# Sandwich kernel, local attention: key copy moved to ScalarE, paired values moved to DMA, the projection ahead of the scores, feed-forward banks alternating by group

### Which function is being tuned?

```python
def _layer(x, wqkv, qs, ksc, wo, lg, lb, w1, b1, w2, b2):      # DEPTH = 2 layers
    h = shift_token(x)                       # half of the features come from the token before
    q, k, v = split(h @ wqkv)                # 8 heads of 64
    q = l2norm(q) * qs; k = l2norm(k) * ksc
    q, k = rotary_xpos(q, k)
    o = local_attention(q, k, v)             # windows of 64 keys: own window and the one before
    x = x + o @ wo
    h = layernorm(shift_token(x)) * lg + lb
    a, g = split(h @ w1 + b1)                # 2 x 341
    return x + (a * gelu(g)) @ w2 + b2
```

### Which lines change?

In the attention the copy of the keys goes from VectorE to ScalarE, behind the copy of q. ScalarE no longer writes the paired values (two copies per tile): SyncE issues two DMAs from `v` to `v_pair` instead. TensorE does the output projection ahead of the scores instead of behind them. On ScalarE the exponential of the second half goes behind the copies of the turned probabilities, and the copy of the weighed values goes ahead of that of q. In the feed-forward part the bank pair of a chunk is (group + chunk) % 2 instead of chunk % 2, so the first chunk no longer takes the bank of the previous group's last chunk, and VectorE adds a group's result behind `f_gate_2` and `f_scale_next` instead of ahead of them.

```diff
+            def pair_v(l, n):                                  # SyncE
+                m = l * NT + n
+                i, b = n // 8, n % 8
+                sp.wait_ge(v_sb, m + 1)
+                sp.dma_start(v_pair[0:64, i % 2 * 8 + b, :, :], v[0:64, m % 4, :, :]).then_inc(pair_in[m % 4], 16)
+                sp.dma_start(v_pair[64:P, (i + 1) % 2 * 8 + b, :, :], v[64:P, m % 4, :, :]).then_inc(pair_in[m % 4], 16)
...
+                for n in range(NT):
+                    pair_v(l, n)
                 for g in range(NG):
                     shift_half(l, g)
...
                     pe.wait_ge(pT_sb, 2 * m + 2)
-                    pe.wait_ge(v_sb, 3 * m + 3)
+                    pe.wait_ge(v_sb, m + 1)
+                    pe.wait_ge(pair_in[m % 4], 32 * (m // 4 + 1))
...
                 pipeline(NT, [(qk, 1), (turn_p_0, 4), (turn_p_1, 4), (values, 1), (attend, 4), (turn_qk, 2),
-                              (shift_h, 0), (score, 2), (project, 4)])
+                              (shift_h, 0), (project, 4), (score, 2)])
...
                     for c, (at, size) in enumerate(HC):
-                        pe.wait_ge(hid_sb, 3 * m + (c - 1 if c else 0))
+                        pe.wait_ge(hid_sb, max(0, 3 * m + c - 1))
                         for bank, col in ((F_A, at), (F_G, HID + at)):
-                            mm = pe.matmul(ps[0:size, bank + c % 2, :], w1[:, col:col + size], fT,
+                            mm = pe.matmul(ps[0:size, bank + (m + c) % 2, :], w1[:, col:col + size], fT,
...
-                def pair_v(n):
...
-                    act.copy(v_pair[0:64, i % 2 * 8 + b, :, :], heads_of(slice(0, 64))).then_inc(v_sb, 1)
-                    act.copy(v_pair[64:128, (i + 1) % 2 * 8 + b, :, :], heads_of(slice(64, P))).then_inc(v_sb, 1)
...
+                def copy_k(n):
+                    m = l * NT + n
+                    i, b = n // 8, n % 8
+                    act.wait_ge(qkT_ps, m + 1)
+                    act.wait_ge(scored, max(0, m - 7))
+                    act.copy(kT[:, b, :, :, i % 2, :],
+                             ps[:, T_QK + 1, :].rearrange("p (c a k) -> p c a k", c=LP, a=2)).then_inc(k_sb, 1)
...
-                pipeline(NT, [(copy_raw_q, 1), (exps_1, 3), (copy_raw_k, 1), (copy_pT_0, 4), (copy_pT_1, 4), (copy_v, 1),
-                              (pair_v, 1), (square, 1), (copy_q, 2), (copy_hT, 0), (copy_oT, 4), (rnorms, 1),
+                pipeline(NT, [(copy_raw_q, 1), (copy_raw_k, 1), (copy_pT_0, 4), (copy_pT_1, 4), (exps_1, 3), (copy_v, 1),
+                              (square, 1), (copy_oT, 4), (copy_q, 2), (copy_k, 2), (copy_hT, 0), (rnorms, 1),
                               (exps_0, 2)])
...
-                pipeline(NT, [(residual, 5), (f_first, 4), (unit_length, 2), (cosines, 1), (reciprocals, 3), (copy_k, 2),
-                              (norm_squares, 1), (softmax_shift_0, 2), (softmax_shift_1, 2)])
+                pipeline(NT, [(residual, 5), (f_first, 4), (unit_length, 2), (cosines, 1), (reciprocals, 3), (norm_squares, 1), (softmax_shift_0, 2), (softmax_shift_1, 2)])
...
-                pipeline(NG, [(f_gate_0, 2), (f_centre_next, 0), (f_gate_1, 2), (f_variance_next, 0), (f_result, 3),
-                              (f_gate_2, 2), (f_scale_next, 0)])
+                pipeline(NG, [(f_gate_0, 2), (f_centre_next, 0), (f_gate_1, 2), (f_variance_next, 0),
+                              (f_gate_2, 2), (f_scale_next, 0), (f_result, 3)])
```

More of the change, by code:

```diff
@@ L536, in local_transformer @@
         F_T, F_A, F_G, F_Y = 1, 2, 4, 6
+        pair_in = [sem(f"pair_in{n}") for n in range(4)]
         moved = [sem(f"moved{n}") for n in range(RING)]
@@ L703, in values @@
                     pe.wait_ge(hT_sb, m + 1)
-                    pe.wait_ge(v_sb, 3 * m)
+                    pe.wait_ge(v_sb, m)
                     pe.matmul(ps[:, T_V, :], hT[:, :], wqkv[:, 2 * INNER:3 * INNER], start=True, stop=True)\
@@ L934, in f_gelu @@
                         act.wait_ge(fa_ps, 3 * m + c + 1)
-                        act.wait_ge(hid_sb, 3 * m + (c - 1 if c else 0))
-                        act.activation(gate[0:size, c % 2, :], ps[0:size, F_G + c % 2, :], ACT.Gelu,
+                        act.wait_ge(hid_sb, max(0, 3 * m + c - 1))
+                        act.activation(gate[0:size, (m + c) % 2, :], ps[0:size, F_G + (m + c) % 2, :], ACT.Gelu,
                                        bias=b1g[0:size, c:c + 1]).then_inc(gelu_sb, 1)
@@ L995, in unit_length @@
                         .then_inc(united, 1)
[L997 to L1003, removed]
                 def softmax_shift(n, r):
@@ L1074, in f_gate @@
                         dve.wait_ge(fy_ps, max(0, m - 1))
-                        dve.scalar_tensor_tensor(out=hidden(m, c)[0:size, :], in0=ps[0:size, F_A + c % 2, :],
-                                                 scalar=b1a[0:size, c:c + 1], in1=gate[0:size, c % 2, :],
+                        dve.scalar_tensor_tensor(out=hidden(m, c)[0:size, :], in0=ps[0:size, F_A + (m + c) % 2, :],
+                                                 scalar=b1a[0:size, c:c + 1], in1=gate[0:size, (m + c) % 2, :],
                                                  op0=ALU.add, op1=ALU.mult).then_inc(hid_sb, 1)
```

### What did one profiled run look like?

How to read it: one execution, slowest core, us unless ns; L and a number is a source line. 1 busy time by engine, 2 the same in 40 slices (tenths; PEclk the granted TensorE clock), 3 DMA queues, 4 the chain that set the end, 5 groups by cost and what they waited for, 6 DMA issues and landing times. The chain is left out here.

```text
span 1637.6 us, 35511 instructions
## 1 busy us (share of the span) xinstructions
PE 1223.1 (75%) x11434; PEld 878.0 (54%) x11434; DVE 1146.8 (70%) x2848; ACT 958.8 (59%) x2343; POOL 856.2 (52%) x886
## 2 busy tenths in 40 slices
PE   5888884899999878799999987852213577788890
PEld 3666662566666645466666664531011466677880
DVE  3676763899999856489999986647777775683043
ACT  3666663788888733478888863334444556654340
POOL 4676766777776622377776762232113214541655
PEclk9898986999999989999999999976555788879995
DMA  2000002000000001000000000020030324325651
GB/s 62 2 2 2 2 2 64 2 5 5 5 2 2 2 13 33 15 2 5 6 4 2 2 1 14 4 66 12 26 104 18 110 76 135 117 84 182 212 167 51
DMA packets 67082, 66.39 MB, mean 41 GB/s; under 512 B 18157, under 2 KB 46935, under 8 KB 66903
## 3 DMA queue, kind: packets, MB, share of 16 engines
q1 hardware_dynamic: 62807, 55.73, 11.0%
q0 software_dynamic: 4096, 8.40, 1.6%
HBM read 46.10 MB, written 15.93 MB: 38 GB/s over the span
## 5 line engine op out<-in xcount | busy, mean ns | idle before, releaser
L632 POOL TENSOR_TENSOR lt_t_sin<-lt_raw,lt_rot 128x512 f32<-128x512 f32 x128 | 161.9, 1285 | 168.6 <-ACT lt_raw L834 157.1
L1744 ACT ACTIVATE re_add<-re_link 128x8 f32<-128x8 f32 x512 | 111.2, 217 | 164.5 <-DVE re_link L1938 159.2
L1938 DVE TENSOR_TENSOR_SCAN re_link<-re_mul,re_add 128x24 f32<-128x24 f32 x512 | 107.2, 209 | 74.7 <-ACT re_add L1744 42.2
L641 POOL TENSOR_TENSOR lt_t_cos<-lt_t_cos,lt_t_sin 128x1024 f32<-128x1024 f32 x64 | 151.2, 2363 | 0.6
L1542 PE MATMUL ps<-re_xgT,re_ring 128*128 128x128 f32 x736 | 115.7, 308 | 37.2 <-ACT re_xgT L1725 22.6
L647 POOL TENSOR_TENSOR lt_prob<-lt_prob,lt_rden 128x512 f32<-128x512 f32 x128 | 133.2, 1042 | 19.3 <-DVE lt_rden L1028 19.3
L862 ACT ACTIVATE lt_prob<-lt_prob 128x512 f32<-128x512 f32 x128 | 80.7, 631 | 88.3 <-DVE lt_prob L1012 88.3
L698 PE MATMUL ps<-lt_wqkv,lt_hT 128*128 128x512 f32 x256 | 123.9, 607 | 9.4 <-ACT lt_hT L827 5.9
L1542 PEld LDWEIGHTS ps<-re_xgT,re_ring 128*128 128x128 f32 x736 | 103.3, 217 | 48.3 <-issue 47.9
L1447 POOL DMA_INDIRECT re_xg_hbm<-re_tok,re_slots x64 | 64.4, 1006 | 95.0 <-DVE re_slots L2129 77.4
L801 PE MATMUL ps<-lt_raw,lt_w 128*128 128x512 f32 (+1 forms) x192 | 92.7, 634 | 25.6 <-DVE lt_hid L1075 11.6
(11 more groups left out here) (277 smaller groups left out, 3480.2 us busy)
## 6 DMA issues: line engine op xcount, KB each, us to landing
re_ring<-re_pack_hbm SPq DMA_DIRECT2D x92, 256.0 KB, 2.7
re_res_hbm<-re_res SPq DMA_DIRECT2D x20, 256.0 KB, 3.3
lt_older<-A SPq DMA_DIRECT2D x16, 127.0 KB
re_pack_hbm<-re_late SPq DMA_DIRECT2D x1, 2032.0 KB
X<-L_attn_x_dram SPq DMA_DIRECT2D x3, 512.0 KB
lt_wqkv<-L_ffn_wqkv_dram SPq DMA_DIRECT2D x2, 768.0 KB, 7.7
out_dram<-X SPq DMA_DIRECT2D x3, 512.0 KB, 3.5
re_xg_hbm<-re_xg SPq DMA_DIRECT2D x1, 1472.0 KB, 13.1
```

The costliest lines, as they stand in the source:

```text
L632: pool.tensor_tensor(t[:, :, :, to], u[:, :, :, frm], r[:, :, to].unsqueeze(2).to_broadcast([P, 2, LH, half]), ALU.mult)\
L641: pool.tensor_tensor(t, t, t_sin[:, :], ALU.add).then_inc(roped, 1)
L1744: act.activation(add[:, i % 2, t + 1, :, H_], link[:, i % 2, t, :, A_], ACT.Tanh).then_inc(h_sb, 1)
L1938: dve.tensor_tensor_scan(row[0], row[1], row[2], 0.0, ALU.mult, ALU.add).then_inc(linked, 1)
```

### What were the times without the change?

| what | value |
|---|---|
| time, median of 3 runs | 1635.03 us (1631.65 to 1635.84) |
| profiled execution, its own time | 1639.57 us |
| its span | 1637.6 us |
| two attention stretches, 300 to 585 and 700 to 975 us | granted TensorE clock 1.00 in both |
| PE, DVE, ACT, POOL busy in 300 to 585 us | 262.53, 253.30, 227.42, 199.92 us |
| two feed-forward stretches, 606 to 665 and 995 to 1060 us | PE busy 49.82 and 53.51 us, granted clock 1.00 and 0.95 |

### What was expected?

The prediction took an attention loop through TensorE, VectorE and ScalarE, and TensorE's own work in the feed-forward part, as bounds: 1635 + 7 - 21 = 1621 us, between 1602 and 1636 us.

### Did it help?

The kernel now needs 0.54% less time.

The changed kernel takes 1624.52 us (median of 7 runs, 1623.44 to 1628.44) against 1634.61 us before (7 runs, 1629.42 to 1635.96): a ratio of 0.9946, 95% interval 0.9932 to 0.9961, so 10 us less.

A forecast was written before the change was run, and what follows sets the result against it.

The forecast's parts named there:

- The feed-forward term: Feed-forward groups: up projection follows down projection at once, 10.11 us become about 8.6; 14 x 1.53 = 21 us less.
- The step: Attention tile: projection between shift and scores, TensorE waits at second turning; loop 9.4 us, 62 tiles lose about 0.1 each, +7 us.
- three of its terms: Attention loop sum of 9.4 us: reads 2.80, second turning 0.44, projection 1.0 and masks about 0.5 us.
- the way to be slower: Attention: ScalarE's queue of square, weighed values, q and k holds each score back another 0.4 us; 25 us, about 1646; slower 0.13.

### Why was the prediction right, and which term was too small?

The forecast was 1621 us, from a gain of 21 us in the feed-forward part and a loss of 7 us in the attention; the kernel takes 1624.5 us, 10 us less than before. The two parts measured alone were -24 and +16 us, so each was larger than forecast, by 3 and by 9 us, and the errors partly cancel: that the total came within 4 us of the forecast is in part luck. The direction of both parts and their mechanisms were right.

**The main cause is the order of VectorE's queue in the feed-forward part.** Before, the add of a group's result stood ahead of the last gate and waited for the down projection, so the next up projection waited 1.53 us for that gate:

```profile
619.30 0.69 DVE L1092 TENSOR_TENSOR Y<-ps,lt_ab 128x512 f32<-128x512 f32 x1 [2.08 <-PE ps L811]
619.90 0.74 DVE L1075 SCALAR_TENSOR_TENSOR lt_hid<-ps,lt_b1a,lt_gate 85x512 f32<-85x512 f32 x1
...
620.79 5.47 PE L801 MATMUL ps<-lt_raw,lt_w 128*128 128x512 f32 x12 [1.53 <-DVE lt_hid L1075]
```

With only the result put behind the gate and the scale, the kernel took 1610.4 us instead of 1634.3, and a group 8.35 us instead of 10.11. With the whole feed-forward part it took 1610.3 us, so the alternating banks added nothing measurable. Alone they gave 1617.8 us and a group of 8.80 us. The prediction gave the gain to both edits together and did not see that one of them is enough.

**The feed-forward term was right, by an exchange of small errors.** The prediction took the wait of 1.53 us in each of 14 turns, 21 us. The trace before has it only 12 times, six per layer; in front of the second group of a layer the wait is 1.21 us, and 1.00 us of it stays in the changed kernel. On the other hand each of the six turns gained 1.76 us: 1.53 for the wait, about 0.16 because the next up projection also overlaps the end of the down projection, and 0.07 because its second matmul follows its first after 0.43 us and not, as behind the wait, after 0.50. So a group came to 8.35 us and not to the forecast 8.6. Six turns of 1.76 and 0.59 between the last two results are 11.2 us per layer, 22.3 us together; with the entry, the traces show 23.4 us, and the part alone measured 24 us.

**The attention loses, as forecast, but twice as much.** The step said: the projection, hidden behind VectorE's reads before, now stands between shift and scores, TensorE idles at the second turning instead, and the loop is 9.4 us instead of 9.32. The wait is there, 0.60 us per tile, but the loop is 9.53 us. The forecast added the loop up from its stages to 9.4 us, and three of its terms were too small: the second turning starts 0.14 us after VectorE's last read ends (461.78 to 461.92), not 0.06 us; the turning takes 0.47 us start to start, not 0.44; projection and masks 1.52 us, not 1.5. These are 0.13 us together, more than the 0.1 us the forecast had for the whole loss; the other terms came as forecast. The loss of 0.21 us holds for about 56 steady tiles, 12 us, and not for 62.

**The rest of the attention's loss was not in the sum:** the last four intervals between residuals take 32.2 us instead of 29.5 in layer 1 and 32.1 instead of 30.8 in layer 2, where TensorE's granted clock fell (last section). These 2.7 and 1.3 us and the 12 us of the steady tiles are the 16 us by which the attention came out longer: the attention part alone measured 1651.1 us against 1635.0, where 7 us more had been forecast.

**That the place of the projection is what costs is shown by putting it back:** with everything else as changed and the projection behind the scores again, the kernel took 1604.9 us instead of 1624.5 and a tile 9.14 us. The other attention edits together are thus a gain of 0.18 us per tile; with the projection behind, the scores wait 0.36 us for the key copy. In the kernel before, the projection ahead of the scores (with its input copied ahead of q) made a tile 10.86 us and the kernel 1732.0 us, because ScalarE still had two paired copies and a square in front of the projection's input. So moving the paired values to DMA, the key copy to ScalarE and the exponential back shortened the loop, and the projection's place spent more than that. Which of the three shortened it, and by how much, no run shows.

**What was named as the way to be slower, ScalarE's longer queue holding back the scores, did not happen in the changed kernel.** The key copy ended at 456.50 + 0.59 = 457.09 us, 0.8 us before the scores at 457.87. The DMAs of the paired values landed in 2.3 us (median), and no TensorE wait in the steady tiles was for them.

### What carries over to other kernels?

When two engines hand work back and forth, removing work from one of them shortens nothing unless it lies on the loop that goes through both: VectorE lost 0.69 us of work per tile here, the tile became no shorter, and VectorE idled 1.60 us in front of its first maximum instead of 0.39. A stage of TensorE that runs while another engine works can be free where it stands and cost time where it is moved into the loop, so write down the loop before moving it. Here a projection 1.0 us long cost 0.39 us per tile (9.53 instead of 9.14), since the loop without it was held by ScalarE's copies instead. In an in-order queue look first for an operation that waits long and has a short, urgent one behind it: exchanging the two was the cheapest edit and gave the largest gain.

### What did the runs show of the hardware?

In these traces VectorE and GpSimd held each other up where VectorE's instruction had two inputs in SBUF and GpSimd's read SBUF too. GpSimd's rotation (two instructions) takes 2.51 us in the kernel before, where it runs beside VectorE's cosines, which read PSUM, and 3.33 us in the changed kernel, where it begins beside the unit-length product, which reads two SBUF operands:

```profile
461.89 1.22 DVE L1005 TENSOR_TENSOR lt_t_cos<-lt_t_cos,lt_rn 128x1024 f32<-128x1024 f32 x1
...
462.16 3.33 POOL L642 TENSOR_TENSOR lt_t_sin<-lt_raw,lt_rot 128x512 f32<-128x512 f32 x2 [1.90 <-ACT lt_raw L845]
```

Here only GpSimd's became longer: the first of its two instructions took 2.09 us instead of 1.27, VectorE's product 1.22 us in both kernels. With the feed-forward scale and GpSimd's bias add both did: the scale took 1.72 and the add 1.67 us in the kernel with the alternating banks alone, where they overlap, and 0.69 and 1.27 us in the changed kernel, where they don't. The Trainium skill states when this happens in its page "SBUF — State Buffer", section "Who interferes with whom": a VectorE instruction with both tensor inputs in SBUF contends with GpSimd's reads. This case's traces agree on when it happens. By the Trainium skill's page "SBUF — State Buffer", section "SBUF: two separate sides", the one that starts first holds the shared ports for its whole instruction and only the other is held up. The rotation fits that: it began 0.27 us behind VectorE's product. The add and the scale do not: the add began first and still took 0.40 us more, the scale 1.03 us more, and the measurement decides. The add also overlaps the gate ahead of the scale, and times on GpSimd are rough, so what lengthened the add stays open. GpSimd has time to spare in the attention, so the longer rotation cost nothing that the traces show.

The granted clock of TensorE fell at the end of the attention in the changed kernel. The windows view of the changed kernel and then of the kernel before (stretch, length, busy time and instructions of PE, PEld, DVE, ACT and POOL, granted clock, DMA share, GB/s):

```profile
565.00:570.00 5.00, 3.36 (x40) 2.78 (x40) 4.38 (x9) 2.33 (x4) 1.38 (x3) 0.67 0.08 20
570.00:575.00 5.00, 4.95 (x55) 4.43 (x52) 0.00 (x0) 1.66 (x3) 0.84 (x1) 0.65 0.08 18
```

```profile
565.00:570.00 5.00, 2.86 (x45) 2.18 (x45) 4.77 (x9) 2.22 (x4) 1.50 (x2) 1.00 0.01 3
570.00:575.00 5.00, 4.03 (x54) 3.00 (x52) 2.79 (x5) 1.71 (x3) 1.19 (x2) 1.00 0.00 0
```

The full clock of 2.4 GHz (1.00) held through these stretches before; after the change the mean was 0.67 and 0.65, so it was partly at 1.2 GHz, and the turning of q and k took 1.97 us instead of 1.09. Ahead of it TensorE had waited 1.63 us at the first turning of the probabilities and 0.70 us at the second. This is not the change's alone. The last four intervals took 32.1 to 32.2 us in all four attention stages traced with the change's attention lines (both layers of the changed kernel and of the kernel with only its attention part). In the eight stages traced with the attention lines as before they took 29.4 or 29.5 us five times, and 30.7, 30.8 and 32.0 us in the other three, where the granted clock fell too: in layer 2 of the kernel before it was 0.66 from 975 to 980 us. No run here isolates what lets the clock fall; that stays open, as does the part of the 2.7 us that it accounts for.
